# Mask and decay inside the row maximum of two cross-attention layers

## The edit

VectorE's maximum becomes two `tensor_tensor_reduce` for each head, one for each half of the queries: each adds a table (`BIAS`: mask or decay) to the scores out of PSUM, writes the sums, which nothing reads, to the on-chip memory, and gives the maximum. TensorE's matmuls ahead of the maximum that added mask or decay are gone in both layers (`off_blocks`, `bias(..., False)`, with the table `EQ`). Ahead of the exponentials, the first layer adds no mask any more: GpSimd sets the masked entries of the exponentials to zero in place by one `affine_select`, and the products with the values wait for that. The second layer still adds its decay there. The products with the values come one step later, and in the first layer GpSimd splits the maxima of a batch after its tenth mask.

```diff
             KEYS = [P, S] if causal else [S, S]
-            NBLK = 3 if causal else 2
+            KEYS_AT = [0, P] if causal else [0, S]
...
-            M = [cut(NBLK * H).rearrange("p (t h) -> p t h", t=NBLK) for _ in range(2)]
+            M = [cut(2 * H).rearrange("p (t h) -> p t h", t=2) for _ in range(2)]
+            NB = P + S if causal else 2 * S
+            BIAS = cut(NB)
+            summed = [cut(NB) for _ in range(3)]
...
                     if causal:
-                        pool.affine_select(out=MASK, in_=MASK, compare_op=ALU.is_ge, fill=-BIG, base=0,
-                                           pattern=[[1, P]], channel_multiplier=-1).then_inc(table, 1)
+                        for c in (0, 2 * P):
+                            pool.affine_select(out=BIAS[:, c:c + P], in_=BIAS[:, c:c + P], compare_op=ALU.is_ge,
+                                               fill=-BIG, base=0, pattern=[[-1, P]], channel_multiplier=1)\
+                                .then_inc(table, 1)
...
+                    dve.scalar_tensor_tensor(out=BIAS, in0=BIAS, scalar=-1.0, in1=BIAS, op0=ALU.mult,
+                                             op1=ALU.max).then_inc(s, 1)
...
+                    dve.tensor_scalar(BIAS, BIAS, dec[:, 0:1], -1.0, ALU.mult, ALU.mult).then_inc(n_("decay_rows"), 1)
...
-                    dve.wait_ge(s, 36)
+                    dve.wait_ge(s, 38)
                     for t in range(2):
                         for g in range(4):
                             dve.tensor_copy(KX5[:, g, t, :, 16:32],
                                             over(lhs[:, t].rearrange("p r x -> p (r x)"), 4, 1))\
                                 .then_inc(n_("decay_rows"), 1)
                         for v in range(2):
-                            for to in (MX5, EX5):
-                                dve.tensor_copy(to[:, v, t, :, 16:32],
-                                                over(rhs[:, v, t].rearrange("p r x -> p (r x)"), 4, 1))\
-                                    .then_inc(n_("decay_rows"), 1)
+                            dve.tensor_copy(MX5[:, v, t, :, 16:32],
+                                            over(rhs[:, v, t].rearrange("p r x -> p (r x)"), 4, 1))\
+                                .then_inc(n_("decay_rows"), 1)
...
                     def score_q(a, t):
 
                         b, g, r = place(a)
                         c0 = P * t if causal else S * t
-                        pe.matmul(PS[:, a % 3, c0:c0 + KEYS[t]],
-                                  QS[r:r + 32, bass.ds(stack_col(b, g) + t * P, P)],
-                                  KS[r:r + 32, bass.ds(stack_col(b, g), KEYS[t])],
-                                  start=(t == 0), stop=True, skip_group_check=True)
-
-                    def off_blocks(a, t):
-
-                        r = place(a)[2]
-                        pe.matmul(PS[:, a % 3, S * t:S * t + S], SEL[r:r + 32, t * P:(t + 1) * P],
-                                  EQ[r:r + 32, S * t:S * t + S], start=False, stop=True, skip_group_check=True)
-
-                    def bias(bk, transposed):
-                        if causal:
-                            pair = (identb[:, :], MASK)[::1 if transposed else -1]
-                            pe.matmul(PS[:, bk, NCOL:NCOL + P], pair[0], pair[1], start=False, stop=True,
-                                      skip_group_check=True)
-                            return pe.matmul(diagonal(bk), pair[0], over(pair[1], 2), start=False, stop=True,
-                                             skip_group_check=True)
+                        return pe.matmul(PS[:, a % 3, c0:c0 + KEYS[t]],
+                                         QS[r:r + 32, bass.ds(stack_col(b, g) + t * P, P)],
+                                         KS[r:r + 32, bass.ds(stack_col(b, g), KEYS[t])],
+                                         start=(t == 0), stop=True, skip_group_check=True)
+
+                    def bias(bk):
                         for c in range(4):
                             to = PS[32 * c:32 * c + 32, bk, :].rearrange("p (x c) -> p x c", c=P)\
...
-                    def step(first, second, lead, late):
+                    def step(first, second, lead):
 
                         if first is not None:
                             begin(first)
...
                             if first is not None:
                                 score(first, t)
                             if second is not None:
-                                less_max(second, t)
+                                subtracted = less_max(second, t)
                             if lead is not None:
-                                score_q(lead, t)
-                            if late is not None and not causal:
-                                off_blocks(late, t)
+                                scored = score_q(lead, t)
+                        if lead is not None:
+                            scored.then_inc(n_("A"), 1)
                         if second is not None:
-                            bias(3 + slot(second) % 3, True).then_inc(n_("S"), 1)
-                        if late is not None:
-                            bias(late % 3, False).then_inc(n_("A"), 1)
+                            if causal:
+                                subtracted.then_inc(n_("S"), 1)
+                            else:
+                                bias(3 + slot(second) % 3).then_inc(n_("S"), 1)
 
...
                         if t == 0:
-                            pe.wait_ge(n_("exp"), slot(4 * q + 3) + 1)
+                            if causal:
+                                pe.wait_ge(n_("masked"), 4 * q + 4)
+                            else:
+                                pe.wait_ge(n_("exp"), slot(4 * q + 3) + 1)
                             if j == 0:
...
-                        step(None, None, a, a - 1 if a else None)
+                        step(None, None, a)
                         keep_busy(1)
                     maxima(0)
-                    step(0, None, None, LEAD - 1)
+                    step(0, None, None)
                     for n in range(NH):
                         b, m = divmod(n, H)
                         if m == 13 and b + 1 < B:
                             maxima(b + 1)
-                        step(at_most(n + 1), n, at_most(n + LEAD), at_most(n + LEAD - 1) if n else None)
-                        if n >= 5 and n % 4 == 1:
-                            values((n - 5) // 4, 0)
+                        step(at_most(n + 1), n, at_most(n + LEAD))
                         if n >= 6 and n % 4 == 2:
-                            values((n - 6) // 4, 1)
+                            values((n - 6) // 4, 0)
+                        if n >= 7 and n % 4 == 3:
+                            values((n - 7) // 4, 1)
...
                         dve.wait_ge(n_("A"), a + 1)
-                        dve.tensor_reduce(M[b % 2][:, :, pos_],
-                                          PS[:, a % 3, 0:NCOL].rearrange("p (x c) -> p x c", x=NBLK), AX_X,
-                                          ALU.max).then_inc(n_("max"), 1)
-                        if causal and pos_ == H - 1:
-                            m = M[b % 2]
-                            dve.wait_ge(n_("max"), a + 1)
-                            dve.tensor_tensor(m[:, 1, :], m[:, 1, :], m[:, 2, :], ALU.max).then_inc(n_("folded"), 1)
+                        for t in range(2):
+                            c = KEYS_AT[t]
+                            last = dve.tensor_tensor_reduce(
+                                out=summed[a % 3][:, c:c + KEYS[t]], in0=PS[:, a % 3, c:c + KEYS[t]],
+                                in1=BIAS[:, c:c + KEYS[t]], scale=1.0, scalar=LOW, op0=ALU.add, op1=ALU.max,
+                                accum_out=M[b % 2][:, t, pos_:pos_ + 1])
+                        last.then_inc(n_("max"), 1)
...
-                    s, k = n_("split"), 0
-                    for b in range(B):
+                    def split(b):
+                        s, k = n_("split"), 2 * NV * (b + 1)
                         m = M[b % 2]
-                        if causal:
-                            pool.wait_ge(n_("folded"), b + 1)
-                        else:
-                            pool.wait_ge(n_("max"), H * (b + 1))
+                        pool.wait_ge(n_("max"), H * (b + 1))
...
+
+                    def masked(n):
+                        pool.wait_ge(n_("exp"), slot(n) + 1)
+                        pt = PT[:, n % 8, :].rearrange("p (x c) -> p x c", c=P)[:, DIAG, :]
+                        pool.affine_select(out=pt, in_=pt, compare_op=ALU.is_ge, fill=0.0, base=0,
+                                           pattern=[[0, 2], [1, P]], channel_multiplier=-1).then_inc(n_("masked"), 1)
+
+                    split(0)
+                    for n in range(NH):
+                        if causal:
+                            masked(n)
+                        if n % H == 9 and n // H + 1 < B:
```

(43 more changed lines are left out.)

## The program it belongs to

```python
def _L0_xattn_ref(kv, q, Wq, bq, Wk, bk, Wv, bv, Wo, bo):
    ...
    scores = jnp.einsum('bhqd,bhkd->bhqk', qh, kh) * scale
    mask = jnp.arange(Lkv)[None, :] <= jnp.arange(Lq)[:, None]
    scores = jnp.where(mask[None, None], scores, -jnp.inf)
    attn = jax.nn.softmax(scores, axis=-1)
    out = jnp.einsum('bhqk,bhkd->bhqd', attn, vh)
...
def _L1_xattn_ref(query, key, value, wq, bq, wk, bk, wv, bv, wo, bo, time_decay):
    ...
    scores = jnp.einsum('bhqd,bhkd->bhqk', Q, K) / jnp.sqrt(jnp.float32(Dk))
    decay = -time_decay * jnp.abs(pos[:, None] - pos[None, :])
    scores = scores + decay[None, None, :, :]
    attn = jax.nn.softmax(scores, axis=-1)
    ctx = jnp.einsum('bhqk,bhkd->bhqd', attn, V)
```

## The kernel as it stood

| what | value |
|---|---|
| time, median of 3 runs (lowest to highest) | 1063.73 us (1063.23 to 1066.03) |
| the profiled execution: its time, its span | 1062.83 us, 1061.1 us |
| first layer's steps: first maximum starts, last exponential starts | 156.0 us, 325.7 us |
| second layer's steps: first maximum starts, last exponential starts | 613.8 us, 787.8 us |
| 180 to 300 us (first layer): maxima, TensorE, VectorE, ScalarE, GpSimd busy | 100, 116.57, 62.31, 53.64, 4.65 us |
| 640 to 765 us (second layer): the same | 103, 119.53, 77.75, 68.07, 9.31 us |
| granted TensorE clock in both stretches | 1.00 |

### Its profile

The page is one execution under the profiler, slowest core; times in us unless marked ns, Lnnn a source line. Parts: engine busy times, 40 slices in busy tenths (PEclk is TensorE's granted clock), DMA queues, the critical chain, the costliest instruction groups (busy, mean ns, idle before and its releaser), DMA issues. The chain is left out here.

```text
span 1061.1 us, 19234 instructions
## 1 busy us (share of the span) xinstructions
PE 898.2 (85%) x7596; PEld 515.3 (49%) x7596; DVE 560.8 (53%) x1402; ACT 401.2 (38%) x719; POOL 160.1 (15%) x330
## 2 busy tenths in 40 slices
PE   4739699999996984778487699999988699999998
PEld 3527455555553663444275456555545233333343
DVE  4562645455535495699626556666517243334433
ACT  2324342444444662100234406555544233333333
POOL 4360310000003116343304020100100000000000
PEclk9959899999997698899698899999998899999999
DMA  4000100000000000000001000000000877777774
GB/s 177 1 0 2 40 1 1 2 2 1 2 2 1 1 1 1 0 1 0 1 1 40 1 2 3 3 3 4 2 2 16 183 167 173 161 171 176 172 166 103
DMA packets 19593, 47.32 MB, mean 45 GB/s; under 512 B 2609, under 2 KB 12849, under 8 KB 15409
## 3 DMA queue, kind: packets, MB, share of 16 engines
q1 hardware_dynamic: 19504, 46.10, 18.0%
HBM read 44.52 MB, written 1.57 MB: 43 GB/s over the span
## 5 line engine op out<-in xcount | busy, mean ns | idle before, releaser
L1079 DVE TENSOR_REDUCE AR<-PS 128x3 f32<-128x384 f32 (+1 forms) x256 | 160.0, 625 | 135.3 <-PE PS L949 73.1
L1166 ACT ACTIVATE AR<-PS 128x384 f32<-128x384 f32 (+1 forms) x256 | 139.2, 545 | 146.5 <-PE PS L949 79.9
L1748 DVE TENSOR_TENSOR AR<-AR 128x512 f32<-128x512 f32 x128 | 88.5, 692 | 148.2 <-ACT AR L1771 135.4
L1785 PE MATMUL PS<-AR 128*128 128x512 f32 x256 | 135.3, 610 | 10.4 <-DVE AR L1748 10.4
L1771 ACT ACTIVATE AR<-PS 128x512 f32<-128x512 f32 x128 | 76.4, 597 | 156.7 <-PE PS L1828 156.6
L1828 PE MATMUL PS<-AR 128*128 128x512 f32 x256 | 131.5, 596 | 0.0
L933 PE MATMUL PS<-KS,QS 32*128 32x256 f32 (+1 forms) x512 | 126.5, 326 | 0.0
L913 PE MATMUL PS<-QS,KS 32*128 32x256 f32 (+1 forms) x512 | 119.9, 313 | 4.6 <-ACT AR L1166 3.1
L924 PE MATMUL PS<-MT,SEL 32*128 32x256 f32 (+1 forms) x512 | 120.1, 314 | 0.0
L913 PEld LDWEIGHTS PS<-QS,KS 32*128 32x128 f32 x512 | 74.9, 183 | 69.1 <-issue 38.0
L1785 PEld LDWEIGHTS PS<-AR 128*128 128x128 f32 x256 | 40.4, 190 | 84.7 <-DVE AR L1748 83.5
(11 more groups left out here) (275 smaller groups left out, 1487.5 us busy)
## 6 DMA issues: line engine op xcount, KB each, us to landing
AR<-gates SPq DMA_DIRECT2D x64, 512.0 KB, 6.3
AR<-in_ctxT SPq DMA_DIRECT2D x8, 256.0 KB, 3.1
AR<-in_wup SPq DMA_DIRECT2D x32, 64.0 KB, 1.8
AR<-in_wdown SPq DMA_DIRECT2D x32, 64.0 KB, 2.0
W<-in_wts SPq DMA_DIRECT2D x2, 768.0 KB, 8.8
X<-in_x SPq DMA_DIRECT2D x4, 256.0 KB, 4.0
out_x<-AR SPq DMA_DIRECT2D x4, 256.0 KB, 2.2
RO<-in_rows SPq DMA_DIRECT2D x1, 738.0 KB, 6.3
```

Of the source, the lines that this page charges most:

```text
L1079: dve.tensor_reduce(M[b % 2][:, :, pos_], PS[:, a % 3, 0:NCOL].rearrange("p (x c) -> p x c", x=NBLK), AX_X, ALU.max).then_inc(n_("max"), 1)
L1166: act.activation(PT[:, h % 8, 0:NCOL], PS[:, 3 + slot(h) % 3, 0:NCOL], ACT.Exp)\
L1748: dve.tensor_tensor(hw[c % 2], chunk(CB[k % 3], c), si[c % 2], ALU.mult)\
L1785: pe.matmul(acc(c), lhs, hw[c % 2][0:rows_], start=False, stop=True, skip_group_check=True)\
```

## Forecast, written ahead of the run

TensorE bounded both layers' steps before, and VectorE would after. First layer 24 and 5 us, second layer 11 us, sum 40; VectorE's waits between steps give back some 7, so 33 us off: 1031 us, range 1014 to 1049.

## Timing with the edit

Run time went up by 3.2%.

The kernel after took 1098.88 us (median of 4 runs, 1089.45 to 1103.98) against 1063.93 us before (median of 4): slower, ratio 1.0315, 95% interval 1.0236 to 1.0393. The profiled execution took 1089.45 us with a span of 1087.6 us, against 1062.83 and 1061.1 us before. The mean granted clock over the span fell from 0.929 to 0.813.

The account below looks back on a forecast made before the run.

Parts of the forecast that it names:

- the strongest way to the slower side: First layer: TensorE waits, its clock falls, 0.76 us doubles to 1.52, 34 us more; about 1087 us; chance of slower 0.07.
- VectorE becoming the bound: First layer: VectorE's sums take 0.87 us a head, 0.97 with other work, and set the pace; 24 us saved over 105 steps.
- GpSimd off the path: First layer: GpSimd has little other work there, so it stays off the path; no time was given for it.
- The second layer's gain of 11 us: Second layer: step falls from 1.21 us to VectorE's 1.10, as TensorE needs only 1.03; 105 x 0.11 = 11 us saved.
- VectorE's term: Second layer: VectorE needs 2 x (418 + 81) = 1.00 us, 1.10 with other work, so 0.11 us saved a step.

## Afterwards

### Why the prediction was wrong

The kernel went from 1063.93 to 1098.88 us. The main cause: without the mask matmuls TensorE's granted clock fell from 1.00 to 0.50 in the first layer, and that layer went from 169.7 to 188.9 us, 19 of the 26.5 us by which the profiled execution's span grew. Taking the matmuls away alone, with VectorE and GpSimd as before, gave the same fall (clock 0.50 from about 158 us on, first layer 185.9 us, 1082.44 us in all). Putting all of the first layer's mask matmuls back into the change gave 1.00 and 171.3 us, and 1076.76 us in all.

1. The forecast was 1031 us, 33 us less than before. For the first layer it took 0.44 us of mask matmuls out of TensorE's step of 1.20 us, reckoned the rest, 0.76 us, at the clock of before, and let VectorE set the pace at 0.97 us. That is the step that failed: the clock was taken as given, while it hung on the matmuls that went. At 0.50 the first layer took (107 exponentials start between 200 and 340 us) 140/107 = 1.31 us a head, more than the 1.20 us before.

2. The fall of the clock stood in the prediction as the strongest way to the slower side, with 1087 us; the profiled execution took 1089.45, the median 1098.88. It was given too little weight, 0.07, and that its number came close is luck. It had 34 us lost in the first layer, from a step doubled to 1.52 us, where 1.31 us a head and 19 us were measured, and 11 us won in the second, where 1 us was. It was also put down to TensorE waiting in each step. The runs say otherwise: with only the matmuls gone the clock fell while TensorE was busy 2.00 of 2.00 us and VectorE waited for it. With half of the mask matmuls put back, and the clock held over the first 23 steps (which only run ahead) by a second filling matmul in each, it fell amid steps of 0.70 us that had followed each other without a wait for 3.3 us. In the first layer the level went with what the steps hold: with all of the mask matmuls there the clock stayed at 1.00, with half or none it did not. Which property of these matmuls counts (they use 128 of the array's rows where the scores' use 32, and bf16), or whether it is the time that they put between the scores' matmuls, was not tried.

3. The profile's busy share gave no sign of it: TensorE was busy 116.42 of 120 us at 0.50 after, and 116.57 of 120 us at 1.00 before. The Trainium skill (TensorE: Matmul & The Clock Gate, "What's actually happening") says that a monitor sets this clock by how busy TensorE has been, and that activity releases the throttle. The two levels are as the page has them; busy in the sense of the profile did not release it here.

4. VectorE becoming the bound: this did not happen, and its term was oversized. Forecast were 0.87 us a head in the first layer, from 286 and 418 ns and 81 ns for each read of the accumulator, added up. The durations were right (291, 421 and 83 ns), but they overlap. After, where one head follows another without a wait, the timeline has

```profile
243.70 0.29 DVE L1072 CUSTOM_DVE_ANT_0 AR<-PS,AR 128x128 f32<-128x128 f32 x1 [0.30 <-PE PS L932]
243.91 0.08 DVE L1072 DVE_READ_ACCUMULATOR2_ANT AR<- 128x1 f32 x1
243.91 0.42 DVE L1072 CUSTOM_DVE_ANT_0 AR<-PS,AR 128x256 f32<-128x256 f32 x1
244.26 0.08 DVE L1072 DVE_READ_ACCUMULATOR2_ANT AR<- 128x1 f32 x1
244.26 0.28 DVE L1072 CUSTOM_DVE_ANT_0 AR<-PS,AR 128x128 f32<-128x128 f32 x1
```

From one head's first sum to the next head's it is 244.26 - 243.70 = 0.56 us, as long as the plain maximum that the sums replaced (558 ns). In the second layer it is 703.44 - 702.75 = 0.69 us, where 1.00 was forecast and the plain maximum took 691 ns:

```profile
702.75 0.42 DVE L1072 CUSTOM_DVE_ANT_0 AR<-PS,AR 128x256 f32<-128x256 f32 x1 [0.34 <-PE PS L932]
...
703.10 0.42 DVE L1072 CUSTOM_DVE_ANT_0 AR<-PS,AR 128x256 f32<-128x256 f32 x1
...
703.44 0.42 DVE L1072 CUSTOM_DVE_ANT_0 AR<-PS,AR 128x256 f32<-128x256 f32 x1
```

So adding the mask or the decay inside the maximum cost VectorE no pace at all.

5. GpSimd off the path: right. With all of the first layer's mask matmuls back and the clock at 1.00, the first layer took 171.3 us with VectorE's sums and GpSimd's masks, and 170.7 us without them.

6. The second layer's gain of 11 us: its pace came out, by luck, and its sum did not. At 1.00, between 682 and 762 us after, 73 exponentials start, 80/73 = 1.10 us a head (1.10 forecast, 1.21 before). But the forecast had VectorE set it, which needs 0.69 us; TensorE did, busy 83.41 of the 88 us from 672 to 760 us. Of the 0.36 us that sixteen small matmul records took in a step, half was to go; the eight that stayed still took 0.25 us, so 0.11 us went, the same 0.11 us that VectorE's term had given. The clock fell here as well in the steps that run ahead (0.56 from 634 to 662 us), so the first exponential came 662.6 - 634.0 = 28.6 us after the first maximum, against 637.5 - 613.8 = 23.7 us before, and it dipped once more (0.77 from 760 to 782 us). The layer took 173.1 us, 174.0 before. Other executions fared worse with the same second layer: it took 181.0 us with all of the first layer's mask matmuls put back and 186.0 us with half of them, at mean clocks over the layer of 0.82 and 0.79, against 0.87 here and 1.00 before. What sets these differences was not tried.

7. The other 7 us of the profiled execution lie behind the second layer: from its last exponential to the first weight load of the last stage's loop (L1785) it took 859.7 - 807.1 = 52.6 us, against 833.7 - 787.8 = 45.9 us before. The clock was 0.50 still in the window from 827 to 832 us, where before it was 0.94 from 803 to 808 us. Whether the clock is the cause there was not tried. Nor was it shown, by stretches, where the other runs' further 6 to 15 us went; their mean clocks were lower still (0.797 to 0.808, against 0.813).

### What to carry to other kernels

Before matmuls are counted as a saving, look at the granted clock of the stretch and ask what keeps it there. In the first layer's steps of small, packed matmuls the clock held only with the mask matmuls among them, and removing them cost 19 us of that layer; removing half was worse than removing all (1155.34 and 1098.88 us), since what stayed ran at half the clock. A run that takes the matmuls away and puts nothing in their place tells this before the rest is built: here it took 1082.44 us, more than the kernel before, with less to do. Read the granted clock beside the busy share, never the busy share alone, and price a change at both levels before it is made.

### What the runs showed of the hardware that was not expected

TensorE stayed at 0.50 for more than 180 us while the profile had it busy for 97% of the time, and with only the matmuls gone it fell to it after some 7 us without any wait. The first layer's steps without the mask matmuls, or with half of them, went down from 1.00; with all of them they held it. On VectorE the sums with a maximum overlap: a read of an accumulator (83 ns) begins together with the next sum and adds nothing to the pace, and sums of 291 and 421 ns follow each other every 0.21 and 0.35 us. GpSimd's masking of 128x256 took 406 ns.
